# ScalarE's weight slices moved between a step's third and fourth decays, with a new plan of slices, and VectorE's moments of y one scan later

**Profiler page.** The page is one execution under the profiler, slowest core; times in us unless marked ns, Lnnn a source line. Parts: engine busy times, 40 slices in busy tenths (PEclk is TensorE's granted clock), DMA queues, the critical chain, the costliest instruction groups (busy, mean ns, idle before and its releaser), DMA issues.

```text
span 3812.2 us, 58284 instructions; the slowest of 8 cores (3790.9 to 3812.2 us)
## 1 busy us (share of the span) xinstructions
PE 3408.2 (89%) x17412; PEld 2248.2 (59%) x17412; DVE 2779.2 (73%) x3153; ACT 2175.1 (57%) x4062; POOL 1984.5 (52%) x1629
## 2 busy tenths in 40 slices
PE   6987898878887779888769999999997999999998
PEld 5776787767776677777754444444443444444443
DVE  4979989999998799999987777777775443433432
ACT  5978778788788788888766777777530000000000
POOL 4988989999998799999980222222210000000000
PEclk9789889999999999999989999999999999999999
DMA  6868476484664665747556888888747757655661
GB/s 211 244 188 258 156 222 194 161 259 160 222 193 167 214 200 186 227 164 243 156 189 219 258 256 259 283 284 285 219 142 222 183 132 164 156 149 142 160 160 50
DMA packets 339224, 756.47 MB, mean 198 GB/s; under 512 B 187616, under 2 KB 196448, under 8 KB 293600
## 3 DMA queue, kind: packets, MB, share of 16 engines
q1 hardware_dynamic: 314448, 645.52, 55.5%
q0 software_dynamic: 24080, 106.97, 9.8%
q10 hardware_dynamic: 384, 0.26, 0.0%
HBM read 577.28 MB, written 118.75 MB: 183 GB/s over the span
## 4 chain that ended last, share of the span: by engine, by line
PE 54%; DVE 12%; issue 12%; POOL 11%; ACT 7%; DMA 4%; DVEq 0%; SPq 0%; POOLq 0%; ACTq 0%
PE pb L1551 23%; PE pb L1532 22%; POOL ub L1326 8%; DVE pb L1102 6%; PE pb L1459 5%; ACT pb L746 3%; DVE hcb L1118 3%; PE pb L1474 2%; DVE hcb L1102 1%; PE pb L1441 1%; ACT wsl L676 1%; DMA xq2t<-xq 1%; POOL hcb L1367 1%; DMA bbf<-bc_s 1%; POOL dxt L1313 1%
## 5 line engine op out<-in xcount | busy, mean ns | idle before, releaser
L1326 POOL TENSOR_TENSOR ub<-dxt,bbf 128x1024 f32<-128x1024 f32 x512 | 1203.6, 2361 | 49.4 <-DMA bbf<-bc_s 30.9
L1459 PE MATMUL pb<-xlt,wxt 128*128 128x256 f32 x4096 | 976.1, 396 | 94.4 <-DVE dtb L1086 93.1
L746 ACT ACTIVATE pb<-dtb,appT 128x255 f32<-128x255 f32 x2048 | 846.1, 460 | 180.9 <-DVE pb L1102 93.0
L1459 PEld LDWEIGHTS pb<-xlt,wxt 128*128 128x128 f32 x4096 | 797.4, 199 | 224.1 <-issue 114.3
L1532 PE MATMUL pb<-w1s,xq1t 128*128 128x512 fp8e4 x4096 | 891.9, 381 | 21.8 <-DVE hb L1232 21.8
L1102 DVE TENSOR_TENSOR_SCAN pb<-pb,ub 128x1024 f32<-128x1024 f32 x352 | 807.4, 2294 | 123.0 <-ACT pb L746 92.5
L1551 PE MATMUL pb<-w2s,xq2t 128*128 128x512 fp8e4 x4096 | 884.2, 379 | 0.0
L1474 PE MATMUL pb<-identT,hcb 128*128 128x128 f32 x4096 | 569.5, 301 | 251.3 <-DVE hcb L1118 202.5
L1474 PEld LDWEIGHTS pb<-identT,hcb 128*128 128x128 f32 x4096 | 531.0, 158 | 293.2 <-issue 290.4
L1532 PEld LDWEIGHTS pb<-w1s,xq1t 128*128 128x128 bf16 x4096 | 401.9, 98 | 511.4 <-issue 33.6
L1551 PEld LDWEIGHTS pb<-w2s,xq2t 128*128 128x128 bf16 x4096 | 400.8, 98 | 483.3
(11 more groups left out here) (104 smaller groups left out, 2634.5 us busy)
## 6 DMA issues: line engine op xcount, KB each, us to landing
wxt<-wxpt SPq DMA_DIRECT2D x128, 1024.0 KB, 8.8
wsl<-w1t SPq DMA_DIRECT2D x72, 1024.0 KB, 7.7
wsl<-w2t SPq DMA_DIRECT2D x64, 1024.0 KB, 6.5
gp<-w2t SPq DMA_DIRECT2D x128, 512.0 KB, 5.3
g_s<-gb SPq DMA_DIRECT2D x256, 256.0 KB, 3.8
gp<-g_s SPq DMA_DIRECT2D x128, 512.0 KB, 4.9
w1r<-w1t POOLq DMA_DIRECT2D x112, 512.0 KB, 5.9
tok<-x SPq DMA_DIRECT2D x32, 1024.0 KB, 9.7
```

Of the source, the lines that this page charges most:

```text
L746: e.activation(out=a_ps[g % 2][:, n * TC + 1:(n + 1) * TC], in_=dtb[k % 3][:, 1:TC], func=AF.Exp, scale=app[:, dh * NST + s:dh * NST + s + ...
L1326: e.tensor_mul(ub[:, at_:at_ + 4 * TC].rearrange("p (n t) -> p n t", n=4), dxt[k % 2].unsqueeze(1).to_broadcast([128, 4, TC]), bbf[:, j * ...
L1459: mm = e.matmul(x_ps, wxt[k % 2][:, dc * 128:(dc + 1) * 128], xlt[c % 2][:, dc * TC:(dc + 1) * TC], start=(dc == 0), stop=(dc == ND - 1))
```

**Old kernel.**

| | us |
|---|---|
| median of 3 runs | 3806.24 (3801.8 to 4172.59) |
| profiled execution, its own time | 3813.78 |
| its span on the slowest core (core 7) | 3812.2 |
| spans of the 8 cores | 3790.9 to 3812.2 |
| granted TensorE clock of the cores | 0.951 to 0.962 |
| busy: PE, DVE, ACT, POOL | 3408.2, 2779.2, 2175.1, 1984.5 |

**Reference program.**

```python
def ssm(x, A_log, D, W_xproj):          # x: layer-normed, (8, 2048, 2048)
    x_proj = einsum('bld,ed->ble', x, W_xproj)
    dt = softplus(x_proj[..., :2048]); B = x_proj[..., 2048:2064]; C = x_proj[..., 2064:]
    A = -exp(A_log)                                        # (2048, 16)
    # for each t:  h = exp(dt * A) * h + dt * B * x_t ;  y_t = h . C + D * x_t
    ...
def bitlinear(x, w, b):
    xq = activation_quant(layer_norm(x))
    scale = clip(mean(abs(w)), 1e-8)
    wq = clip(round(w / scale), -1, 1) * scale
    return xq @ wq.T + b
x = x + layernorm(ssm(layernorm(x), ...))
x = x + layernorm(bitlinear(gelu(bitlinear(layernorm(x), w1, b1)), w2, b2))
```

**Modification.** The slices get a plan by step: none in the first two steps of a middle chunk and none in steps 5, 6 and 9, two in steps 7, 13, 14 and 15 (chunks 4 and 5 have one round slice instead in steps 7, 10, 13 and 14). Before, steps 3, 5 and 6 had none and steps 1 and 15 had two. The first chunk has two a step in both, and the last chunk now has pairs in steps 7 to 14. A step's first slice stands between its third and fourth decays (`act_decay(e, k, 2, n)` and `act_decay(e, k, 3, n)`); a round slice's Sign stays at the old place, and so does a step's second slice. The loads are issued by the same loop over `first_of`. VectorE's `y_piece` and `y_moments` come behind a step's fourth scan instead of its third.

```diff
-    slices = [("sum", 0, i) for i in range(NW)] + [("sum", 1, i) for i in range(20)]
-    slices += [("round", 0, i) for i in range(8)] + [("sum", 1, i) for i in range(20, NW)]
+    sums = [("sum", 0, i) for i in range(NW)] + [("sum", 1, i) for i in range(NW)]
+    rounds = [("round", 0, i) for i in range(8)]
+    slices = []
+    early_slices = {}
+    late_slices = {}
     first_of = {}
-    at = 0
     for k in range(NK):
-        first_of[k] = at
-        if k < ND:
-            at += 2
-        elif k % ND not in (3, 5, 6):
-            at += 2 if k % ND in (1, 15) and k < NK - 1 else 1
-        at = min(at, len(slices))
-    first_of[NK] = at
+        c, dh = divmod(k, ND)
+        first_of[k] = len(slices)
+        early_slices[k] = []
+        late_slices[k] = []
+        if c == 0:
+            kinds = "ss"
+        elif c < NCH - 1:
+            kinds = ("", "", "s", "s", "s", "", "", "ss", "s", "", "s", "s", "s", "ss", "ss",
+                     "ss")[dh]
+        else:
+            kinds = ("s", "", "s", "s", "s", "", "", "ss", "ss", "ss", "ss", "ss", "ss", "ss",
+                     "ss", "")[dh]
+        if c in (4, 5) and dh in (7, 10, 13, 14):
+            kinds = "r"
+        for slot, kind in enumerate(kinds):
+            (late_slices if slot or dh == 0 and c else early_slices)[k].append(len(slices))
+            slices.append((sums if kind == "s" else rounds).pop(0))
...
@@ def act_slice
         e.activation(out=ws[n % 2], in_=ws[n % 2], func=AF.Identity,
                      scale=winv[:, 0:1], bias=magp[:, 0:1]).then_inc(s_wv, 1)
+
+    def act_slice_sign(e, n):
+        _, _, i = slices[n]
         e.wait_ge(s_wv, i + 1)
...
@@ act_ssm, in the loop over k
+            early, late = early_slices[k], late_slices[k]
+            for n in early:
+                act_slice(e, n)
             for n in range(4):
                 act_decay(e, k, 3, n)
...
-            for n in range(first_of[k], first_of[k + 1]):
+            for n in early:
+                if slices[n][0] == "round":
+                    act_slice_sign(e, n)
+            for n in late:
                 act_slice(e, n)
             if k + 1 < NK:
                 for n in range(4):
@@ dve, fill
+            if at_ == 3 and dh % 4 == 0 and k >= 1:
+                y_piece(k - 1)
+                if dh == 0:
+                    y_moments()
...
-            if at_ == 2 and dh % 4 == 0 and k >= 1:
-                y_piece(k - 1)
-                if dh == 0:
-                    y_moments()
```

More of the change, by code:

```diff
@@ L370, in evicted @@
         e.wait_ge(s_me, misc[key] + 1)
-    slices = [("sum", 0, i) for i in range(NW)] + [("sum", 1, i) for i in range(20)]
-    slices += [("round", 0, i) for i in range(8)] + [("sum", 1, i) for i in range(20, NW)]
+    sums = [("sum", 0, i) for i in range(NW)] + [("sum", 1, i) for i in range(NW)]
[3 more added lines that the diff above has]
+    late_slices = {}
     first_of = {}
-    at = 0
     for k in range(NK):
-        first_of[k] = at
-        if k < ND:
-            at += 2
-        elif k % ND not in (3, 5, 6):
-            at += 2 if k % ND in (1, 15) and k < NK - 1 else 1
-        at = min(at, len(slices))
-    first_of[NK] = at
-    assert at == len(slices)
+        c, dh = divmod(k, ND)
[15 more added lines that the diff above has]
+            slices.append((sums if kind == "s" else rounds).pop(0))
+    first_of[NK] = len(slices)
+    assert not sums and not rounds
     def w_src(m, i):
```

**After the run.** Run time stayed within half a per cent, down by 0.37%.

The changed kernel takes 3790.32 us (median of 8 runs, all of them counted, 3788.33 the fastest) against 3804.02 us of the kernel before in the same 8 rounds, a ratio of 0.9963 with a 95% interval of 0.9953 to 0.9974. Direction and verdict (within 2%) came as forecast; the size did not, and the time is inside the stated range, 3742 to 3803. In some executions of every kernel here the cores of one die, or of both, run at a lower clock; the ratios and all times of the experiments are of the other executions, and where cores 0 to 3 or 4 to 7 are read alone, an execution counts in which they themselves were not slowed.

What follows compares the result with a forecast made beforehand. Bound: 128 steps of VectorE and GpSimd, both nearly full, floor about 1930 - 65 us, then TensorE's matmuls. Gains of about 50 us, less 5 and 10, made 35 us less: 3771 us, between 3742 and 3803.

Steps and rivals of the forecast that it cites:

- 12 + 14 + 25: VectorE's removable decay waits: one border, seven places with two slices, a third of the rest; about 50 us.
- nothing is lost behind the scans: After the steps, TensorE's matmuls fill the time, so what the steps save should reach the end whole.
- The 12 us at the border: Border at 1279 to 1292 us: a decay stands behind a Sign waiting for a store; 12 us counted as removable.
- Two us at each of seven places with two slices: Two slices ahead of one decay make VectorE wait; one ahead of each of two decays can be hidden.
- - 5 - 10: Taken off the 50 us gain: perhaps 5 us for the last chunk's pairs, 10 us for GpSimd's limit.
- GpSimd's limit: GpSimd is as full as VectorE in the steps, so 10 us of the gain does not come back.
- the cost of pairs: Last chunk now gets pairs of slices in eight steps, which gives back perhaps 5 us.
- B's loads stay: GpSimd's 30.9 us of waits for B loads in the steps remain, since the loads' issue doesn't move.
- the moments of y only change places: In the steps, moving VectorE's moments of y was given no gain or loss.
- A third of the other waits: VectorE's remaining waits for decays in the steps: a third counted as removable, 25 us.
- The strongest way to the other side: ScalarE's late a0 and decays go entirely, B and C loads come sooner: 3725 us; over 2% faster, chance 0.07.

**Why the forecast of a gain was right and its size was not.**

Main cause: the gain is that of the eight round slices, and the rest of the change nearly cancels itself. With only the round slices spread over two chunks and split around the fourth decay, everything else as before, the scans ended 21.9 us earlier (mean of the cores), against 28.0 for the whole change, and the kernel took 3792.96 us (one execution) on a chip where before takes 3808.5. With the whole change but the round slices nearly in a row as before, the scans ended 3 us earlier (four cores), and the kernel took 3813.65 us (one execution) on that chip; its cores 0 to 3 ended 1.2 us ahead of those of before on the mean of five executions.

The forecast summed 12 + 14 + 25 = about 50 us of gains, took off 5 + 10, and came to 35. In the two profiles the same terms are 10.4 + 16.8 + 31.6 = 58.8 us of gains and 30.8 of losses, which makes the 28.0 of the scans. The medians are only 13.7 us apart, mostly because the profiled execution of before was 9.8 us above its median; which terms hold these 10 us or so is not known.

**That nothing is lost behind the scans: right in kind.** The long matmul stages behind the scans passed the gain on. In the two profiles the slowest core's last step began 24.7 us earlier and its span was 24.6 us shorter.

**The 12 us at the border where a Sign waited for the store of the slice before: right in size.** That step became 10.4 us shorter with the change and 10.8 us with the round slices' part alone. The reason given, that the new plan has no slice there, was wrong: a sum slice stands there (at 1251.53 us), and it has no Sign and waits for no store.

**Two us at each of seven places with two slices, 14 in sum: right as a gain, wrong as a net gain.** Step 2, which follows the place in step 1, became 16.8 us shorter in the seven chunks. But 13.2 us came back in steps 4 and 8 of the same chunks.

**The step that failed is the term "- 5 - 10" for what comes back.** It stood for 5 us from pairs of slices and 10 us from GpSimd. The two losses measured 17.5 and 13.2 us, twice as much:

- GpSimd: VectorE now comes to step 4 some 2.5 us sooner, and GpSimd does not. Behind its wait for B at a border GpSimd waits for no other engine longer than 0.2 us. On the slowest core it took 62.6 to 64.7 us from there to step 4's second carry (before, 62.8 us at the least) and another 60.3 to 60.4 us to step 8's, the same as before. In all seven chunks the third scan of steps 4 and 8 now begins 0.24 us behind that carry. So VectorE waits there: its waits for GpSimd's operand rose from 8.4 to 26.3 us. With 4.7 us less work for GpSimd in each chunk, steps 4 and 8 gave back 13.1 us and those waits halved. The forecast had named GpSimd's limit, and had its size within a third.
- Pairs ahead of a border: the forecast put the cost of pairs into the last chunk, which lost nothing (0.8 us in all). It came in steps 13 and 15 of chunks 1, 2, 3 and 6, 17.5 us, where two more 1 MB slice loads stand in the queue with the next chunk's B and tokens; step 15's slice waited 6.39 us for its load at one border, with a decay behind it. The size is that of one profile: with the moments put back, and with less work for GpSimd, the same plan lost 9.0 and 10.7 us in these steps. With one slice each in steps 13 and 14, step 15 fell from 16.0 to 17.0 us to at most 13.8.

**What GpSimd could give set the limit.** With B's loads staying, as the forecast assumed, GpSimd had only its 33.7 us of waiting for a0 to give, less than the 35 of the sum, which had been added up from VectorE's waits. It gave 29.0 (20.0 with the round slices alone), and its wait for B grew by 4.7. GpSimd's work is the same in these kernels, and on the slowest core of each the last step's first scan follows the sum of its waits for B, a0 and VectorE: before 65.1 us, scan at 1977.5; the whole change 40.3, 1952.8; the round slices alone 43.7, 1957.2; the moments back 63.2, 1974.3; the sum slices at the old place 63.4, 1975.3.

The forecast said that B's loads stay because their issue doesn't move. Their place in the program stayed, but what stands around it did not: GpSimd's wait for B went from 30.9 to 35.6 us, and to 49.1 us with all sum slices at the old place, each in one profile. The Trainium skill, "DMA: Bandwidth & Descriptors", section "Queues, rings and completion order", says that on each DMA engine descriptors are consumed in ring order. The trace is in line with it, though it shows no order by itself: a slice load issued at 997.7 us, behind a token load and B's, was used only from 1010.5 us on.

**That the moments of y only change places: wrong.** With them back behind the third scan, the ratio to before was 0.9997 instead of 0.9963, some 13 us more, and in the profile the scans ended 23.5 us later. An early slice delays ScalarE's copy of y by 2.1 us, and VectorE's statistics waited 22.8 us for it instead of 7.7. The early place and the later moments need each other: with the sum slices back at the old place the kernel took 3804.52 and 3810.38 us (before there 3808.5), with the moments back 0.9997 of before, so with either taken back alone the gain in the time is about zero. The new plan without both was not run.

**A third of the other waits, 25 us: nearly right in sum, by luck.** "A third" had no rows behind it. 31.6 us came: 13.5 from the other round slices, which put Identity and Sign, 4.1 us, ahead of one decay; 7.3 in chunk 0, where the forecast expected nothing since it keeps two slices a step; and 10.9 scattered over the other steps.

The strongest way to the other side, past 2%, supposed that B and C come sooner and the late decays go. The decays' waits went from 103 to 64 us and B came later, so it was far off.

**What to carry to other kernels.**

Two engines with the same busy share cannot be told apart by it: VectorE had 1749.63 and GpSimd 1757.43 us of 1930. The Trainium skill, "Perfetto Trace Analysis", section "Identifying the Most-Contended Engine", says to find the bottleneck by occupancy; that narrows it to these two here, and steps 4 and 8 show that the limit changes from one to the other between steps, so a gain in one step must be followed to the next step where the other engine is full. An upper bound for a gain comes from the fullest engine's waits, here GpSimd's 33.7 us for a0 as long as B's loads stay, and not from those of the engine that is watched. Split a change into its parts before valuing it: here 8 of 136 slices carried the time, and taking back either of two other parts cost some 13 us. When work moves in front of an engine's operation, list everything that stands behind it in that engine's order, since others wait for those too.

**What had not been expected of the hardware.**

In the profile after, one core of each neighbouring pair ended 19 to 25 us ahead of the other (3767.4 and 3787.6, 3767.2 and 3785.9, 3758.4 and 3781.3, 3762.1 and 3786.8 us); before, the gaps were 4 to 14 us. Which core of a pair leads differs from run to run. The metric is the slowest core, so the pair's trailing one counts. The cause was not looked for.

A 1 MB slice load of the changed kernel landed after 6.8 to 7.9 us in the median, but one was used only 12.8 us after its issue at the border from chunk 3 to 4 (issued at 997.7 us, ScalarE idle for it until 1010.5), where loads of tokens, B and projection weights had been issued within 6 us of it.
